# A graph network kernel: ScalarE builds one of the four one-hots of the counting phase

**Profile.** The page is one execution under the profiler, slowest core; times in us unless marked ns, Lnnn a source line. Parts: engine busy times, 40 slices in busy tenths (PEclk is TensorE's granted clock), DMA queues, the critical chain, the costliest instruction groups (busy, mean ns, idle before and its releaser), DMA issues. The chain is left out here.

```text
span 10732.1 us, 221104 instructions
## 1 busy us (share of the span) xinstructions
PE 8490.8 (79%) x46692; PEld 6063.2 (56%) x46692; DVE 6939.4 (65%) x22074; ACT 5107.8 (48%) x13139; POOL 5020.4 (47%) x5910
## 2 busy tenths in 40 slices
PE   6899967996655876876788889559985599757997
PEld 1345436774444666765567778556545464455645
DVE  7999975444577556557788658457535583356738
ACT  0366623552135456455466559225542275324648
POOL 0277733555766743733766756770007600373003
PEclk9999977998878999989999889679997799878996
DMA  0000001224666777778887349456554575555648
GB/s 6 1 3 3 3 14 39 66 66 123 205 215 205 207 233 261 207 232 275 254 263 238 105 128 318 145 151 215 194 189 143 153 258 189 163 151 188 217 152 290
DMA packets 966036, 1735.16 MB, mean 162 GB/s; under 512 B 178237, under 2 KB 181378, under 8 KB 965418
## 3 DMA queue, kind: packets, MB, share of 16 engines
q1 hardware_dynamic: 827690, 1496.60, 42.1%
q0 software_dynamic: 137984, 234.70, 9.1%
HBM read 982.50 MB, written 748.13 MB: 161 GB/s over the span
## 5 line engine op out<-in xcount | busy, mean ns | idle before, releaser
L855 DVE TENSOR_TENSOR acc<-acc,part 128x128 f32 (+1 forms) x3136 | 954.7, 304 | 1439.7 <-issue 576.3
L751 POOL DMA_INDIRECT rows<-h,idx x1568 | 1554.1, 991 | 503.4 <-issue 467.4
L1829 POOL MEMSET power<- 128x2 f32 (+1 forms) x6 | 0.6, 100 | 2174.8 <-POOLq L2004 1107.9
L1603 PE MATMUL spread<-z,select 128*128 128x128 f32 x4704 | 685.7, 292 | 295.0 <-issue 162.7
L914 PE MATMUL in<-ident,rows 128*128 128x128 f32 x1176 | 265.7, 366 | 734.7 <-DMA rows<-h,idx 734.7
L1603 PEld LDWEIGHTS spread<-z,select 128*128 128x128 f32 x4704 | 606.1, 202 | 369.2 <-issue 212.7
L901 PE MATMUL part<-equal,rows 128*128 128x128 f32 x3136 | 486.0, 303 | 317.7 <-issue 113.4
L2052 ACT ACTIVATE wide_sb<-wide,affine 128x512 f32<-128x512 f32 x588 | 456.3, 778 | 571.2 <-PE wide L2082 511.4
L485 PE MATMUL look<-table,lo_t 128*128 128x392 f32 x1568 | 699.1, 527 | 6.8
L901 PEld LDWEIGHTS part<-equal,rows 128*128 128x128 f32 x3136 | 436.0, 211 | 441.7 <-issue 331.8
L1860 DVE BATCH_NORM_STATS2 stats<-y 128x512 f32 (+2 forms) x294 | 204.9, 697 | 714.1 <-PE y L2090 714.1
(11 more groups left out here) (356 smaller groups left out, 23862.9 us busy)
## 6 DMA issues: line engine op xcount, KB each, us to landing
near<-sum_r SPq DMA_DIRECT2D x686, 256.0 KB, 4.1
sum_r<-acc SPq DMA_DIRECT2D x392, 256.0 KB, 2.8
own<-self_q SPq DMA_DIRECT2D x294, 256.0 KB
sum_r<-sum_sb SPq DMA_DIRECT2D x294, 256.0 KB, 2.7
plus<-groups SPq DMA_DIRECT2D x294, 256.0 KB, 2.7
groups<-u_t SPq DMA_DIRECT2D x294, 256.0 KB
z_t<-groups SPq DMA_DIRECT2D x294, 256.0 KB
groups<-y_t SPq DMA_DIRECT2D x294, 256.0 KB
```

The costliest lines, as they stand in the source:

```text
L751: nc.gpsimd.indirect_dma_start(rows[:, ring, j, :], None, table, bass.IndirectOffsetOnAxis(ap=idx[:, ring, j:j + 1], axis=0)).then_inc(cam ...
L855: nc.vector.tensor_tensor(to, to, of, ALU.add).then_inc(gathered, 1)
L1603: t = nc.tensor.matmul(spread_ps[par][:, j * P:(j + 1) * P], of[:, par, j, :], by[:, par, j, :], start=True, stop=True)
```

**Old kernel.**

- time, median of 3 runs: 10733.23 us (10729.47 to 10751.06)
- the profiled execution: 10733.74 us, span 10732.1 us
- VectorE busy over the span: 6939.4 us (65%)
- ScalarE busy over the span: 5107.8 us (48%)
- TensorE (PE) busy over the span: 8490.8 us (79%)
- last weight load of the counting phase: starts at 387.78 us
- 100 to 150 us: VectorE, TensorE, ScalarE busy: 50.00, 42.76, 0.00 us

**Task.**

```python
def reference(x, src, dst, edge_attr_128, edge_attr_3, edge_weight, ...):
    edge_index = jnp.stack([src, dst])
    x = _layernorm(x + _L0_gnn_ref(x, edge_attr_3, edge_weight, src, dst, 50000, ...))
    x = _layernorm(x + _L1_gnn_ref(x, edge_index, ...))
    x = _layernorm(x + _L2_gnn_ref(x, ..., edge_index, edge_weight))
    x = _layernorm(x + _L3_gnn_ref(x, edge_index, edge_attr_128, ...))
    return x
...
        msg_s = jax.ops.segment_sum(mid_s, receivers, num_segments=num_nodes)
...
        deg = jax.ops.segment_sum(jnp.ones_like(col, dtype=x.dtype), col, num_segments=n)
```

**Change tried.** VectorE no longer builds the low one-hot of order 1. Once ahead of the loop it negates the low bits of order 1 (`minus_lo`), and per step it builds three one-hots instead of four. ScalarE, in two activations per step, computes `apart = |column - key|` and then `relu(1 - apart)`, which is 1 where the column is the key and 0 elsewhere. `apart` has two slots, and the Abs of step t+1 is issued ahead of the Relu of step t. TensorE waits for `low_hot` too before the product of order 1. The helper `wait(engine, sem, value)` waits until the semaphore has reached the value, and leaves out waits on constants of zero or less.

```diff
+        minus_lo, apart = sb("minus_lo", [P, T]), sb("apart", [P, 2, P], F16)
...
+            nc.vector.tensor_scalar(minus_lo[:, :], lo[1][:, :], -1.0, None, ALU.mult).then_inc(keyed, 1)
+
+            def count_hots(t, slot):
+                nc.vector.tensor_scalar(one_lo[:, 0, slot, :], k["cols16"][:, 0:P], lo[0][:, ds(t)], None, ALU.is_equal)
+                for c in range(2):
+                    nc.vector.tensor_scalar(one_hi[:, c, slot, :], k["cols16"][:, :], hi[c][:, ds(t)], None,
+                                            ALU.is_equal).then_inc(hot, 1)
...
                     wait(v, counted, 2 * (4 * i + r - 3))
-                    one_hots(4 * i + r, r, hot)
+                    count_hots(4 * i + r, r)
...
         @block.scalar
         def _(act):
+            act.wait_ge(keyed, 1)
+
+            def low_apart(t, slot):
+                wait(act, low_hot, t - 1)
+                nc.scalar.activation(apart[:, slot, :], k["cols16"][:, 0:P], ACT.Abs, bias=minus_lo[:, ds(t)]).then_inc(apart_in, 1)
+
+            def low_one(t, slot):
+                wait(act, apart_in, t + 1)
+                wait(act, counted, 2 * (t - 3))
+                nc.scalar.activation(one_lo[:, 1, slot, :], apart[:, slot % 2, :], ACT.Relu, bias=1.0, scale=-1.0).then_inc(low_hot, 1)
+
+            def low_body(i, last=False):
+                for r in range(4):
+                    if not (last and r == 3):
+                        low_apart(4 * i + r + 1, (r + 1) % 2)
+                    low_one(4 * i + r, r)
+            low_apart(0, 0)
+            low_body(0)
+            with act.Fori(1, G - 1) as i:
+                low_body(i)
+            low_body(G - 1, last=True)
             act.wait_ge(hist, 2)
             nc.scalar.activation(degree[:, :], degree[:, :], ACT.Sqrt).then_inc(rooted, 1)
...
                         wait(pe, hot, 2 * (4 * i + r) + c + 1)
+                        if c:
+                            wait(pe, low_hot, 4 * i + r + 1)
                         nc.tensor.matmul(run_ps[c][:, 0:T], one_lo[:, c, r, :], one_hi[:, c, r, :],
```

More of the change, by code:

```diff
@@ L221, in count_and_rank @@
         passed = sem("passed")
+        keyed, apart_in, low_hot = sem("keyed"), sem("apart_in"), sem("low_hot")
         block = ctx.enter_context(nc.Block())
```

**Forecast.** VectorE bounds the counting phase at 0.787 us per step; ScalarE's chain then limits at 0.286 + 0.368 + 0.05 = 0.70 us, saving 34 us over 392 steps. Expected 10,699 us, range 10,672 to 10,738 us.

**After the run.** New time over old: 0.9983, so close to no change.

The changed kernel takes 10,711.24 us, the median of 20 runs (10,695.75 to 10,729.64), against 10,731.1 us for 20 runs of the kernel before (10,715.45 to 10,751.06). The ratio is 0.9983, with a 95% interval of 0.9977 to 0.9989: faster by 0.17%, or some 18 us (the two medians lie 19.9 us apart), and clear of noise, yet inside the 0.2% that the forecast takes for no change. The profiled run took 10,714.39 us, with a span of 10,712.7 us.

A forecast was written before the change was run, and what follows sets the result against it.

The forecast's parts named there:

- Where the kernel was bound: Counting phase, 79 to 388 us: VectorE full at 0.787 us per step for both orders; TensorE's weight loads wait for it.
- forecast cap on the gain: Counting phase: the 128-wide one-hot leaves VectorE, 0.16 us per step, so VectorE alone needs 0.63 us; at most 63 us.
- ScalarE as the new limit, through its chain: Counting phase: Abs of step t+2 waits for Relu of step t, so ScalarE takes 0.70 us per step against VectorE's 0.63.
- one pipelined activation: ScalarE step in the counting phase: engine time of a 128x128 activation with a per-partition operand, 286 ns.
- one whole activation: ScalarE step in the counting phase: full length of a 128x128 activation with a per-partition operand, 368 ns.
- hand-over: ScalarE step in the counting phase: from an end to the start it releases, about 0.05 us.
- The gain: Counting phase: 392 steps fall from 0.787 to 0.70 us each, saving 34 us.
- the size of a ScalarE step: Counting phase: 0.286 + 0.368 + 0.05 = 0.70 us per step.
- strongest way to the other side: Counting loop: register waits and branch delay ScalarE's issue by 0.1 us or more; step 0.81 us, about 10,742 us, slower.
- The chances: Whole kernel: faster by over 0.2% 0.67, within 0.2% 0.26, slower by over 0.2% 0.07.

**Why the prediction was right about the direction and too high about the gain.**

**The main cause.** The change shortens the counting phase, 392 steps, by 20.7 us (its end moves from 388.16 to 367.42 us), because a step falls from 0.787 us, set by VectorE, to 0.735 us, set by a chain within ScalarE, which now builds one of the four one-hots with an Abs and a Relu. VectorE alone would allow 0.625 us. The chain exists because the intermediate `apart` has two slots: each Abs waits for the Relu just ahead of it to finish. With four slots and nothing else changed a step takes 0.625 us and the kernel 10,668.22 us, against 10,711.24 with two and 10,731.1 before the change.

**Where the kernel was bound: right.** VectorE was the limit before, never idle from 100 to 300 us. The forecast cap on the gain, 63 us, was right too: with four slots VectorE is the limit again, and the phase ends 63.2 us earlier than before the change.

**ScalarE as the new limit, through its chain: right.** The forecast was that each step pays one pipelined activation, one whole activation and a hand-over. The trace after shows this: ScalarE idle for 36.7 of 200 us ahead of the Abs, and 47.2 of TensorE's 56.6 us of waiting ended by ScalarE's one-hot.

**The gain: too high, 34 us forecast, 20.7 us in the phase and 18 to 20 us in the time.** The step that failed is the size of a ScalarE step, summed to 0.70 us from the Abs up to the Relu's start (0.286), the whole Relu (0.368) and the hand-over (0.05). Measured means are 0.308, 0.293 and 0.135, 0.736 us together:

- The hand-over was taken from VectorE's end to TensorE's weight load, 0.05 us. Outside the loop ScalarE's own is 0.04 us, but in the loop it is 0.135 us. This is the largest error: 0.085 x 392 = 33 us. With ScalarE's loop written out the gap was 0.03 us, a step 0.633 us, and the kernel took 10,671.74 us. With one more wait, already satisfied, the gap was 0.20 us, a step 0.80 us, and the kernel took 10,741.8 us.
- The Relu was priced by an activation with a per-partition operand, 368 ns. Its bias and scale are plain numbers, and it took 293 ns: 29 us less over the phase.
- The Abs does have a per-partition bias. From its start to the Relu's it took 0.308 us and not 0.286: some 9 us more.

The first two errors nearly cancel. That the forecast came within some 13 us of the gain is in part luck: with the Relu priced rightly and the hand-over still at 0.05 us, it would have put a step near 0.63 us, and the kernel at VectorE's limit.

The Trainium skill, page "ScalarE: Activation LUTs", section "What ACT_TABLE_LOAD costs", gives 186 ns + 0.833 ns per column for an activation with immediate scale and bias, and about 280 ns + 0.833 ns per column for one whose bias is a pointer operand. For 128 columns that is an estimate of 293 and 387 ns. The trace agrees for the Relu (293 ns) and shows a little more for the Abs (402 ns).

**Why the hand-over grows in the loop.** The trace of the changed kernel has, in the loop, a register instruction ahead of each Abs that carries the wait for the Relu. It starts 0.030 us after the Relu's end, lasts 0.046 us, and the Abs starts another 0.059 us later. With the loop written out there is no such instruction, and the Abs, which carries the wait itself, starts 0.033 us after the Relu's end. So the release of the wait takes 0.03 us in both, and the 0.10 us more is the register instruction on the chain and the time from its end to the Abs. One more satisfied wait put in the same place adds 0.065 us. The Trainium skill, page "Perfetto Trace Analysis", section "Per-instruction lifecycle: what the profiler-reported window actually captures", says that an activation's own wait is served in a wait queue while the sequencer goes on, whereas an instruction that the sequencer alone carries out is waited for in the sequencer, which takes up the next one only afterwards; by that rule the Abs is issued only after the release. The gaps of 0.135 us and of 0.03 to 0.04 us agree with it. How much of the register instruction is owed to the wait and how much to the bias address held in a register was not separated, since writing the loop out removes both.

**The forecast's strongest way to the other side** was that waits on register values and the loop's branch delay the chained issue by 0.1 us or more, to 0.81 us per step. The half on the waits came about, at nearly that size (0.085 us above the assumed hand-over), but it stood against a Relu cheaper by 0.075 us. The branch added nothing visible: no two consecutive Abs starts of the phase lie more than 0.746 us apart, at a median of 0.736 us. The waits off the chain cost nothing either, as the step of 0.625 us with four slots shows.

**The chances** put 0.67 on faster by over 0.2%. The time fell by 0.17%, which is the case of a change within 0.2%, and that had 0.26. At 10,711 us it lies within the stated range of 10,672 to 10,738 us, but 12 us above the 10,699 us expected.

**What to carry to other kernels.**

When an idle engine takes over work as two dependent instructions per step, look at what each waits for: a buffer of two slots that makes an instruction wait for the one just ahead of it puts a whole duration and a hand-over on every step, though the engine's busy share looks harmless (163 of 200 us here). Two more slots of 128x128 in f16 were worth 43 us, twice what the change itself had brought. When an instruction in a loop waits for one of its own engine, with values and addresses in registers, take the price of the hand-over from such a loop and not from a wait on a constant, and price an activation by a row with the same kinds of scale and bias.

**What was not expected of the hardware.**

- A satisfied wait on a register's value is not free when it stands on a chain: one more added 0.065 us to each step on ScalarE. Off the chain such waits are hidden: with four slots and as many waits a step took 0.625 us, VectorE's pace.
- ScalarE's loop written out, with 1,172 instructions in place of 40, ran at 0.633 us per step over the whole phase, and no distance between two steps exceeded 0.714 us.
- The same Abs lasts 0.402 us in the changed kernel and 0.390 us in the mean with four slots, and the Relu 0.293 and 0.307 us: the recorded length of the same activation shifts by 12 to 14 ns between two kernels that differ in its waits and slots alone.
